# A graph layer in strips of 512 rows instead of pairs of 1024

### What is the reference?

```python
xn = layernorm(x)
A = adj + eye(4096)
d = rsqrt(A.sum(axis=1))                       # degrees: sums of rows
x = x + elu((A * d[:, None] * d[None, :]) @ xn @ w)
logits = layernorm(x) @ gate_w + gate_b        # top 2 of 8, softmax of the two
x = x + sum over the two experts of weight * (relu(layernorm(x) @ w1[e] + b1[e]) @ w2[e] + b2[e])
```

### What was edited?

Pairs become strips of 512 rows. `Plan` writes one script of loads, sums, splits and products that all engines follow. Strip t sums its natural rows from column 512 t on (its diagonal block included) in pieces of up to 1 MB on ScalarE; the blocks left of the diagonal are summed on VectorE alone. A diagonal block is loaded when it is multiplied. y is made strip by strip (`prep`), three strips with strip 0, two with strip 1, three with strip 2. The inverse square roots are found on VectorE from an integer guess with three Newton steps. The summing on GpSimd is gone, as is its part of the ELU; result rows are stored by GpSimd. Eight weight tensors, not six, are loaded behind the last blocks. The last strip's last block is multiplied in two halves, with units of two tiles.

```diff
-EARLY = 6
+EARLY = 2 * RING
+NATURAL = [t for t in range(NB)]
+def pieces_of(t):
+    at, width = NATURAL[t] * BW, N - NATURAL[t] * BW
+    tiles = [t * SUB + r for r in range(SUB)]
+    out = []
+    while width >= SLOT // 2 + BW:
+        big = min(SLOT, width)
+        out += [Piece(t, [(n, at, big)]) for n in tiles]
+        at, width = at + big, width - big
...
+            tail[t] = [(t + 1, j) for j in range(t - 1)] if t + 1 < NB else [(0, j) for j in range(2, NB - 1)]
+            order += head[t] + tail[t] + [(t, t)]
+        ends = [(0, [7]), (6, [7]), (5, [6, 7]), (4, [5, 6, 7]), (3, [4, 5, 6, 7]), (1, [3, 4, 5, 6, 7]),
+                (2, [3, 4, 5, 6, 7])]
...
+        def multiply(b):
+            out.extend(before.get(b.n, []))
+            if b.diagonal and not b.sums:
+                out.append(("load", b))
+            if b.diagonal and b.i < 3:
+                out.extend([("split", b), ("z", b.i), ("product", b)])
+            elif b.diagonal:
+                out.extend([("z", b.i), ("split", b), ("product", b)])
+            else:
+                out.extend([("load", b), ("split", b), ("product", b)])
+            out.extend(after.get(b.n, []))
...
+                for k, piece in enumerate(p):
+                    out.append(("piece", piece))
+                    if k in (2, 5):
+                        out.append(("x", 1 + k // 3))
+                    if k in (4, 7):
+                        out.append(("prep", 1 + k // 6))
+                multiply(d)
...
+            early = {1: (3, 4), 2: (5, 6, 7)}.get(t, ())
...
+            for b in front:
+                multiply(b)
+                for piece in pieces[:each]:
+                    out.append(("piece", piece))
+                    if early:
+                        out.append(("x", early[0]))
+                        out.append(("prep", early[0]))
+                        early = early[1:]
+                del pieces[:each]
...
+        def inverse_root(out, a, r, tmp, ready=None):
+            step(dve.tensor_scalar(r.bitcast(I32), a.bitcast(I32), -0.5, GUESS, ALU.mult, ALU.add))
+            for n in range(3):
+                step(dve.scalar_tensor_tensor(tmp, r, -0.5, r, ALU.mult, ALU.mult))
+                step(dve.tensor_tensor(tmp, tmp, a, ALU.mult))
+                last = dve.scalar_tensor_tensor(r if n < 2 else out, tmp, 1.5, r, ALU.add, ALU.mult)
+                if n < 2 or not ready:
+                    step(last)
...
+            if b.older_sum:
+                dve.wait_ge(summed_v, b.older_sum)
+                step(dve.tensor_tensor(out, out, near, ALU.add))
+                dve.tensor_tensor(out, out, far, ALU.add).then_inc(summed_v, 1)
...
         for kind, b in plan.script:
+            if kind == "prep":
+                transposes(2 * b)
+                transposes(2 * b + 1)
+                y_tiles(2 * b)
+                y_tiles(2 * b + 1)
+            if kind == "z" and NATURAL[b]:
+                column_sums(b)
+            if kind == "product":
+                product(b)
+            if kind == "turn":
+                turn_rows(b)
```

More of the change, by code:

```diff
@@ L40 @@
 WIDTHS = dict(ident=P, before=P, lane=P, tile=SLOTS, expert=E, step=NT, column=CW, row=1)
[L43 to L77, removed]
 def const_slices():
@@ L97, in step, with __init__ @@
         self.eng.wait_ge(self.sem, self.n)
+class Piece:
+    def __init__(self, t, runs):
+        self.t, self.runs = t, runs
+        self.width = runs[0][2]
 class Block:
[L103 to L110, removed]
@@ L113, in blocks_of, with __init__ @@
[L113 to L127, removed]
-    return out
+    def __init__(self, i, j):
+        self.i, self.j = i, j
+        self.diagonal = i == j
+        self.sums = j < NATURAL[i]
+        self.first = self.closes = False
@@ new lines, with __init__ @@
+class Group:
+    def __init__(self, i, blocks, whole, ends):
+        self.i, self.blocks, self.whole, self.ends = i, blocks, whole, ends
+class Unit:
+    def __init__(self, u, tile, count):
+        self.u, self.tile, self.count = u, tile, count
+def pieces_of(t):
[6 more added lines that the diff above has]
+        at, width = at + big, width - big
+    if width:
+        together = max(1, SLOT // width)
+        out += [Piece(t, [(n, at, width) for n in tiles[k:k + together]]) for k in range(0, SUB, together)]
+    return out
@@ new lines, with __init__, scripted, numbered @@
+class Plan:
+    def __init__(self):
+        blocks = {(i, j): Block(i, j) for i in range(NB) for j in range(NB)}
+        self.pieces = [pieces_of(t) for t in range(NB)]
+        fill = {1: (0, [1]), 2: (1, [2])}
+        order = [(0, 0)]
+        runs = {t: [(t, j) for j in range(t + 1)] for t in range(NB)}
+        groups = [Group(t, [blocks[k] for k in runs[t]], True, t == NB - 1) for t in range(NB)]
+        head, tail = {}, {}
+        for t in range(1, NB):
+            head[t] = [(t, t - 1)]
+            if t - 1 in fill:
+                i, js = fill[t - 1]
+                head[t] += [(i, j) for j in js]
+                groups.append(Group(i, [blocks[i, j] for j in js], False, False))
+            if t >= 2:
+                head[t].append((t, t - 2))
+            tail[t] = [(t + 1, j) for j in range(t - 1)] if t + 1 < NB else [(0, j) for j in range(2, NB - 1)]
+            order += head[t] + tail[t] + [(t, t)]
+        ends = [(0, [7]), (6, [7]), (5, [6, 7]), (4, [5, 6, 7]), (3, [4, 5, 6, 7]), (1, [3, 4, 5, 6, 7]),
+                (2, [3, 4, 5, 6, 7])]
+        for i, js in ends:
+            order += [(i, j) for j in js]
+            groups.append(Group(i, [blocks[i, j] for j in ((2, 3, 4, 5, 6, 7) if i == 0 else js)], False, True))
+        self.mult = [blocks[k] for k in order]
+        assert len(set(order)) == NB * NB
+        for n, b in enumerate(self.mult):
+            b.n = n
+        for g in groups:
+            g.blocks.sort(key=lambda b: b.n)
+        self.groups = sorted(groups, key=lambda g: g.blocks[-1].n)
+        taken = {}
+        for n, g in enumerate(self.groups):
+            g.n = n
+            g.blocks[0].first, g.blocks[-1].closes = True, True
+        for g in sorted(groups, key=lambda g: g.blocks[0].n):
+            free = [k for k in range(2) if k not in taken or taken[k].blocks[-1].n < g.blocks[0].n]
+            free.sort(key=lambda k: taken[k].n if k in taken else -1)
+            g.buf = free[0]
+            g.before = taken.get(g.buf)
+            taken[g.buf] = g
+            for b in g.blocks:
+                b.group = g
+        self.ending = [g for g in self.groups if g.ends]
+        self.units = [Unit(u, g.i * SUB, SUB) for u, g in enumerate(self.ending[:-1])]
+        tile = self.ending[-1].i * SUB
+        self.units += [Unit(len(self.units) + q, tile + q * YT, YT) for q in range(SUB // YT)]
+        self.script = self.scripted(blocks, head, tail)
+        self.numbered()
+    def scripted(self, blocks, head, tail):
+        end = self.mult[-1].n
+        before, after = {}, {}
+        for g in self.groups:
+            if g is not self.ending[-1]:
+                before.setdefault(min(g.blocks[-1].n + 2, end + 1), []).append(("evict", g))
+        e = d = 0
+        for unit, g in zip(self.units, self.ending[:-1]):
+            e = max(g.blocks[-1].n + 2, e + 2)
+            d = max(e + 1, d + 2)
+            for kind, n in (("exp", e), ("relu", e + 1), ("x2", d), ("norm", d + 1), ("turn", d + 2),
+                            ("turned", d + 4), ("logit", d + 4)):
+                after.setdefault(min(n, end), []).append((kind, unit))
+        out = []
+        def multiply(b):
[9 more added lines that the diff above has]
+            out.extend(after.get(b.n, []))
+        for t in range(NB):
+            d = blocks[t, t]
+            if t == 0:
+                p = self.pieces[0]
+                out += [("x", 0), ("first", 0)] + [("load", d)] * d.sums + [("prep", 0)]
+                for k, piece in enumerate(p):
[5 more added lines that the diff above has]
+                multiply(d)
+                continue
+            early = {1: (3, 4), 2: (5, 6, 7)}.get(t, ())
+            if t < 3 and d.sums:
+                out.append(("load", d))
+            pieces, front = list(self.pieces[t]), [blocks[k] for k in head[t]]
+            each = -(-len(pieces) // len(front)) if pieces else 0
+            for b in front:
[7 more added lines that the diff above has]
+                del pieces[:each]
+            if t >= 3 and d.sums:
+                out.append(("load", d))
+            for k in tail[t]:
+                multiply(blocks[k])
+            multiply(d)
+        for b in self.mult[self.mult.index(blocks[NB - 1, NB - 1]) + 1:]:
+            multiply(b)
+        out.extend(before.get(end + 1, []))
+        return out
+    def numbered(self):
+        n_run = n_sum = 0
+        self.sums_by = [0] * NB
+        free_at = {}
+        for at, (kind, what) in enumerate(self.script):
+            if kind == "piece":
+                free_at[what] = at
```

(277 more changed lines are left out.)

562 lines of the change are left out of this document (110 added, 452 removed).

### What does the profiler show before the change?

The page is one execution under the profiler, slowest core; times in us unless marked ns, Lnnn a source line. Parts: engine busy times, 40 slices in busy tenths (PEclk is TensorE's granted clock), DMA queues, the critical chain, the costliest instruction groups (busy, mean ns, idle before and its releaser), DMA issues. The chain is left out here.

```text
span 929.2 us, 15648 instructions
## 1 busy us (share of the span) xinstructions
PE 726.0 (78%) x5340; PEld 678.7 (73%) x5341; DVE 640.7 (69%) x931; ACT 367.9 (40%) x559; POOL 370.4 (40%) x260
## 2 busy tenths in 40 slices
PE   2664997998999999998999141269999999999900
PEld 2554997998999999998898141248878888888700
DVE  5997757589754899857676859945555555555546
ACT  2569676562454333443543522312222222222223
POOL 2471230037000455027764824535555555555400
PEclk9997997999999999998999555579999999999955
DMA  9679897785467554465552343222222222222169
GB/s 334 233 272 355 326 391 286 272 337 206 166 228 274 195 195 166 159 226 182 182 194 78 114 148 106 108 86 69 73 66 73 69 72 69 68 69 71 58 214 340
DMA packets 58048, 165.59 MB, mean 178 GB/s; under 512 B 5968, under 2 KB 31824, under 8 KB 49552
## 3 DMA queue, kind: packets, MB, share of 16 engines
q1 hardware_dynamic: 45872, 138.98, 41.3%
q0 software_dynamic: 7776, 21.77, 7.5%
q10 hardware_dynamic: 4352, 4.20, 1.3%
HBM read 147.23 MB, written 17.69 MB: 177 GB/s over the span
## 5 line engine op out<-in xcount | busy, mean ns | idle before, releaser
L802 PE MATMUL ps_prod<-w1r,w2l 128*128 128x256 f32 (+1 forms) x2048 | 378.9, 287 | 33.4 <-DVE w1l L616 19.3
L802 PEld LDWEIGHTS ps_prod<-w1r,w2l 128*128 128x128 f32 x2048 | 325.6, 195 | 35.7 <-issue 17.3
L802 PE MATMUL ps_prod<-w1l,w2l 128*128 128x256 f32 (+1 forms) x1024 | 292.6, 286 | 0.0
L586 DVE TENSOR_TENSOR w2l<-raw,w2l 128x2048 fp32r<-128x2048 f32 x64 | 155.3, 2429 | 80.4 <-ACT w2l L398 79.5
L802 PEld LDWEIGHTS ps_prod<-w1l,w2l 128*128 128x128 f32 x1024 | 199.7, 195 | 0.0
L398 ACT ACTIVATE w2l<-raw 128x2048 fp32r<-128x2048 f32 x64 | 122.4, 1913 | 167.0 <-PE ps_prod L802 167.0
L1249 POOL DMA_INDIRECT parts<-yo,dst x71 | 70.1, 987 | 116.2 <-DVE yo L1306 115.8
L1276 ACT ACTIVATE hr<-ps_ht 128x512 fp32r<-128x512 f32 x71 | 42.4, 597 | 117.6 <-PE ps_ht L1363 117.6
L1355 PE MATMUL ps_o<-w2r,hr 128*128 x284 | 85.5, 301 | 4.1 <-issue 2.5
L1241 POOL DMA_INDIRECT xg<-rows,ids x71 | 69.0, 972 | 33.3 <-PE ps_xt L1343 15.8
L1355 PE MATMUL ps_o<-w2l,hr 128*128 x284 | 80.3, 283 | 0.0
(11 more groups left out here) (151 smaller groups left out, 1243.9 us busy)
## 6 DMA issues: line engine op xcount, KB each, us to landing
raw<-adj_in SPq DMA_DIRECT2D x64, 1024.0 KB, 4.9
raw<-adj_rows_in SPq DMA_DIRECT2D x40, 1024.0 KB, 6.8
y<-parts SPq DMA_DIRECT2D x32, 256.0 KB, 8.8
b1a<-w_in SPq DMA_DIRECT2D x10, 512.0 KB, 3.5
acc<-x_in SPq DMA_DIRECT2D x4, 1024.0 KB, 11.5
rows<-sum_v SPq DMA_DIRECT2D x16, 256.0 KB, 2.4
out<-acc ACTq DMA_DIRECT2D x16, 256.0 KB, 5.8
z<-x_in POOLq DMA_DIRECT2D x12, 256.0 KB, 3.2
```

The source lines that it names most:

```text
L586: dve.tensor_tensor(al[:, k, :, :], raw[:, b.slot, :, :], ar[:, k, :, :].bitcast(F32), ALU.subtract).then_inc(a_low, 1)
L802: last = pe.matmul(ps_prod[:, strip, i, :], lhs, rhs, start=(half == 0 and i % 2 == 0 and sub == 0 and q == 0), stop=(half == 1 and sub == ...
```

### How long did it take before?

| what | us |
|---|---|
| median of 3 runs (lowest to highest) | 935.28 (933.92 to 937.64) |
| span of the profiled execution | 929.2 |
| first product on `ps_prod` begins | 87.8 |
| last product on `ps_prod` begins | 506.0 |
| TensorE busy, whole span | 726.0 |
| VectorE busy, whole span | 640.7 |
| DMA moved, whole span | 165.59 MB |

### What was predicted before the run?

The prediction took the kernel to be bound first by loads, then by TensorE. Last product 17 us later, end 12 us shorter: +5 us, so 940 us, range 910 to 964.

### Did it help?

Change in run time: +8.1%.

The changed kernel took 1011.19 us (median, 1006.39 to 1015.73) against 934.70 us for the kernel before: a ratio of 1.0811 (95% interval 1.0768 to 1.0855), 76.5 us slower. The span of its profiled execution is 1009.6 us against 929.2 us.

The account below looks back on a forecast made before the run.

Parts of the forecast that it names:

- the count of blocks done early on: Early products: 11 blocks done at 160 us, about as many as before.
- The start: Up to 160 us: TensorE gets its first product earlier, but the lead doesn't last; 53 blocks are left then.
- 5.7 us a block: Products once TensorE is full: seven blocks in 40 us; the 53 blocks after 160 us take 303 us.
- The first product: Start: one strip's degrees need 8 MB of rows rather than 16, so near 50 us rather than 87.8.
- the preparation of strips 3 to 7: Early strips: it stands, with 7 and 6 MB of rows, between the products of strips 1 and 2.
- The waits at the diagonal: Strips 3 to 7: TensorE idles through degrees, scaling and split ahead of each diagonal product, about 8 us each, 40 us.
- the last product: End of the products: 160 + 303 + 20 + 40, at 523 us against 506, 17 us later.
- The end: After the products: half a strip left to normalise, square root on VectorE, GpSimd's weight work after it; 12 us less.
- VectorE's two passes per summed block: Summing on VectorE: the two passes fit under the 5.7 us of a block.
- The other side's story: Whole kernel: loads at 395 GB/s, degree waits of 5 us, early lead kept, about 912 us; chance of faster 0.37.

### Why was the prediction wrong?

The prediction said slower, by 5 us (940 us, 910 to 964). Slower was right; 1011.2 us lies far outside, and the step that failed is the count of blocks done early on. The main cause of the measured outcome is the order in which the change queues work on engines that take it in order, in two places. With the column sums (TensorE's matmuls that turn a strip's summed blocks into its degrees) and the scaling moved ahead of other products, from strip 3 on, the kernel took 960.2 us, 51.0 us less; with y made in a stage ahead of the products it took 978.0 us, 33.2 us less; with both 928.5 us, 82.7 us less and slightly below the kernel before. That accounts for the 76.5 us.

- **The start: this step failed.** The prediction counted 11 blocks done at 160 us, as many as before. The trace has 5.0 blocks (before: 10.2); the six missing ones, at the prediction's 5.7 us a block, are 34 us. The first product, too, came at 60.1 us, not near 50. The prediction took the preparation of strips 3 to 7 (turning their rows and multiplying them with w) for something that stands between products. But it stands in ScalarE's queue among the pieces too: from 64 us on ScalarE waited 9.2 us for TensorE's turned rows while loaded pieces stood behind it, the ring of four stayed full, and the DMA engines fell to 38% (130 GB/s) between 60 and 100 us, while strip 1 still needed rows. Two later preparations held ScalarE for 9.9 and 9.7 us in the same way, ahead of strip 2's pieces. With y made ahead of the products strip 2 was scaled at 147.9 instead of 181.6 us, and at 240 us 19.0 blocks were done instead of 14.0. That kernel also overlaps its batches of y, which the changed kernel doesn't, so how much of the 33.2 us is the place and how much the overlap is not shown.
- **The waits at the diagonal: the mechanism was right, the size too small.** The prediction took five strips at about 8 us, 40 us. The trace shows five waits of 8.2 us, 41.1 us. Moving the sums and the scaling gave 51.0 us (uncertain by some 4 us, by which the profiled executions differ ahead of strip 3, where the kernels are alike), because each wait also brings TensorE's clock to its 1.2 GHz level: strip 6's diagonal product ran 4.5 us at 0.51 of full clock. The Trainium skill says this in TensorE: Matmul & The Clock Gate, Part 1: "the default state is throttled, and activity releases the throttle"; the trace agrees, since with 56 spare matmuls in each wait the clock stayed at 1.00 and 9.9 us came back, about 2 us a strip. The prediction had no term for it.
- **Two smaller terms that the sum lacked.** The prediction put the last product at 523 us; it began at 597.4 us, 74 us later. The start is 34 us of that and the half clock about 10 us. Behind 160 us TensorE also spent 11.1 us on the matmuls of the column sums themselves and waited 13 us for splits of blocks off the diagonal; the prediction put both at nothing. The few us that are left are not traced.
- **The end: nearly right in size, in part by luck.** 12 us less was forecast, and 11.0 us came. TensorE's wait for the last rows' normalisation fell from 23.1 to 9.9 us, as forecast, and the logits are complete 22 us sooner after the last product than before (18.8 against 41.2 us). But the routing begins only 6.4 us sooner (35.8 against 42.2 us), because GpSimd's work on eight weight tensors, 18.4 us, starts when VectorE is nearly done and the next block of the program waits for it: VectorE sat 16.5 us. The other 4.6 us came behind the start of routing, for a reason that isn't known. No run took the wait for GpSimd away, so what it is worth is open.
- **VectorE's two passes per summed block fit, as said**: two sums of 1.2 us and a split of 2.3 us are 4.7 us a block, under the 5.7 us.
- **The other side's story, loads at 395 GB/s and waits of 5 us,** didn't come about: the DMA engines moved 207 GB/s on average up to 160 us, and the waits were 8.2 us. Fewer loads alone brought nothing: with 8 MB less of rows, summed on VectorE instead, the kernel took 1018.7 us.

The whole sum in the profiled executions: the last product 91.4 us later, the way from there to the routing 6.4 us shorter, the rest 4.6 us shorter: 80.4 us of span.

Two things stay open. The kernel with both parts undone is 0.65% faster than the kernel before; which of the change's other parts that comes from was not tried. And y ahead of the products is a stage built anew, not the old one line for line, so its 33.2 us hold the overlap of its batches and its own small differences too.

### What carries over to other kernels?

When one script orders all engines, check each engine's queue for an item that waits on another engine with urgent, ready work behind it; a small load ring turns that wait into idle DMA engines. Put a chain of small steps (sum, root, scale, split) ahead of products that don't need it, not directly ahead of the one that does. A first product that starts 28 us sooner is worth nothing if the blocks behind it aren't ready: count the blocks done at a later time.

### What did the runs show of the hardware?

The half clock began inside the wait, and more than half of it lay there, where it cost nothing: in strip 6 the granted clock was 0.65 over the 8.3 us of waiting and 0.51 over the first 4.5 us of product, then 1.00. With TensorE kept busy through the wait 36 product matmuls ran in those 4.5 us, where 21 had, and about 2 us a strip came back. So a clock that shows half for long is not to be priced at half of that stretch.

The new inverse root on VectorE, ten small dependent steps, is cheap: about 0.2 us a step, 162 ns of it busy. In the kernel before three steps of the last Newton pass took 1.78, 2.26 and 2.27 us (the median of each of these lines is 0.17 us), while GpSimd was at its weights (520.4 to 535.6 us):

```profile
529.21 1.78 DVE L504 TENSOR_TENSOR rs<-rs 128x8 f32<-128x8 f32 x1 [0.28 <-ACT rs L436]
531.03 2.26 DVE L505 TENSOR_TENSOR rs<-rs 128x8 f32<-128x8 f32 x1
533.32 2.27 DVE L506 TENSOR_SCALAR rs<-rs 128x8 f32<-128x8 f32 x1
```

The Trainium skill, SBUF — State Buffer, section Who interferes with whom, has GpSimd and VectorE share a pair of ports that one instruction holds whole. The trace fits this, though no run changes it alone: in the changed kernel, with GpSimd's weights behind VectorE's last root, each step of the new root at the end took 0.16 to 0.17 us.
